# Top-k attention: the product that marks scores under the second threshold moves from VectorE to GpSimd

### What does this kernel compute?

```python
scores = jnp.einsum('bhqd,bhkd->bhqk', q, k) / HEAD_DIM ** 0.5      # B=2, H=16, S=512, Sk=516
scores = jnp.where(_causal_mask(S, Sk)[None, None], NEG_INF, scores)
topk_vals, topk_idx = jax.lax.top_k(scores, K)                      # K=64
masked = jnp.full_like(scores, NEG_INF).at[bi, hi, si, topk_idx].set(topk_vals)
attn = jax.nn.softmax(masked, axis=-1)
out = jnp.einsum('bhqk,bhkd->bhqd', attn, v)
return out.transpose(0, 2, 1, 3).reshape(B, S, LATENT) @ Wo + bo
```

### Which lines change?

ScalarE's third count already writes the signs: +1 under the threshold, -1 over it. GpSimd multiplies them with the scores into `below`, and VectorE takes its candidates from that; VectorE's own compare and multiply is gone. The second threshold is kept positive. The search for candidates now follows the third count, so the pipeline is one group deeper, with one more buffer of scores and of third counts.

```diff
-YR, ER = 5, 4
+YR, ER = 6, 4
+LEAST = 1.0e-20
-        c2 = sb("c2", [P, 2, GH])
+        c2 = sb("c2", [P, 3, GH])
-        LAG = 4
+        LAG = 5
@@ count (ScalarE)
-                if g >= 2:
+                if done is s_c2:
+                    if g >= 3:
+                        act.wait_ge(s_rank, g - 2)
+                    if g:
+                        act.wait_ge(s_z, g * GH)
+                elif g >= 2:
                     act.wait_ge(used, g - 1)
@@ secant (GpSimd)
                     pool.wait_ge(s_c2, (g - 1) * GH)
-                    pool.wait_ge(s_m16, (g - 1) * GH)
-                pool.tensor_tensor(thr2[:, q, :], thr1[:, q, :], step, ALU.subtract).then_inc(s_thr2, 1)
+                link(pool.tensor_tensor(thr2[:, q, :], thr1[:, q, :], step, ALU.subtract))
+                pool.tensor_scalar(thr2[:, q, :], thr2[:, q, :], LEAST, None, ALU.max).then_inc(s_thr2, 1)
+
+            def turn_above(g):
+
+                if g:
+                    pool.wait_ge(s_m16, g * GH)
+                for u in range(GH):
+                    pool.wait_ge(s_c2, g * GH + u + 1)
+                    pool.tensor_tensor(below[:, u, 0:width(g)], junk[:, 2, u, 0:width(g)], y[:, g % YR, u, 0:width(g)],
+                                       ALU.mult).then_inc(s_z, 1)
@@ GpSimd's steps, after secant(k - 1) and newton(k)
-                    if mine(b, k - 3):
-                        negate(k - 3)
-                        if few_keys(k - 3):
-                            spare_few(k - 3)
+                    if mine(b, k - LAG + 1):
+                        negate(k - LAG + 1)
+                        if few_keys(k - LAG + 1):
+                            spare_few(k - LAG + 1)
+                    if mine(b, k - 2):
+                        turn_above(k - 2)
@@ largest_below (VectorE)
                 if stage == 0:
-                    dve.wait_ge(s_thr2, g + 1)
                     if g >= 2:
                         dve.wait_ge(s_rank, g - 1)
-                    if g:
-                        dve.wait_ge(s_m16, g * GH)
                 for u in range(GH):
-                    yu, z = y[:, g % YR, u, 0:width(g)], below[:, u, 0:width(g)]
-                    if stage:
-                        dve.wait_ge(s_low, (g * 3 + stage - 1) * GH + u + 1)
+                    z = below[:, u, 0:width(g)]
                     if stage == 0:
-                        dve.scalar_tensor_tensor(z, yu, thr2[:, q, u:u + 1], yu, ALU.is_lt,
-                                                 ALU.mult).then_inc(s_low, 1)
-                    elif stage == 1:
+                        dve.wait_ge(s_z, g * GH + u + 1)
                         dve.max(m16[:, q, u, 0:8], z).then_inc(s_low, 1)
-                    elif stage == 2:
+                        continue
+                    dve.wait_ge(s_low, (g * 2 + stage - 1) * GH + u + 1)
+                    if stage == 1:
                         dve.match_replace(z, m16[:, q, u, 0:8], z, SENT).then_inc(s_low, 1)
                     else:
                         dve.max(m16[:, q, u, 8:16], z).then_inc(s_m16, 1)
@@ VectorE's steps
-                        if u == 2 and mine(b, k - 2):
-                            for stage in range(3):
-                                largest_below(k - 2, stage)
+                        if u == 2 and mine(b, k - 3):
+                            for stage in range(2):
+                                largest_below(k - 3, stage)
                         if mine(b, k + 1):
                             take_scores(k + 1, u)
-                        if mine(b, k - 3):
-                            find_rank(k - 3, u)
-                    if mine(b, k - 2):
-                        largest_below(k - 2, 3)
+                        if mine(b, k - LAG + 1):
+                            find_rank(k - LAG + 1, u)
+                    if mine(b, k - 3):
+                        largest_below(k - 3, 2)
```

More of the change, by code:

```diff
@@ L1062, in attention @@
         s_low = sem("low")
+        s_z = sem("z")
         s_few = sem("few")
@@ L1375, in count @@
                                    bias=bias(u), scale=-1.0,
-                                   accum_out=out[:, g % 2, u:u + 1]).then_inc(done, 1)
+                                   accum_out=out[:, g % (3 if done is s_c2 else 2), u:u + 1]).then_inc(done, 1)
             def exponents(g):
@@ L1608, in find_rank @@
                     ins = dve.tensor_tensor(place[:, :, :], rank[:, t, :].unsqueeze(1).to_broadcast(shape),
-                                            c2[:, q, :].unsqueeze(2).to_broadcast(shape), ALU.is_equal)
+                                            c2[:, g % 3, :].unsqueeze(2).to_broadcast(shape), ALU.is_equal)
                     signal(ins)
```

### Where does the old version spend its time?

One profiled execution on the slowest core, in us unless ns is written; L12 is line 12 of the kernel. 1 busy time (PEld: TensorE's weight loads), 2 busy tenths in 40 slices (PEclk: granted clock), 3 DMA queues, 4 the chain that ended last, 5 costly groups with the idle time before them and its releaser, 6 DMA issues. The chain is left out here.

```text
span 1085.3 us, 14074 instructions
## 1 busy us (share of the span) xinstructions
PE 805.2 (74%) x4348; PEld 507.2 (47%) x4348; DVE 660.2 (61%) x2220; ACT 433.3 (40%) x1239; POOL 229.4 (21%) x718
## 2 busy tenths in 40 slices
PE   1867878599998763778748779518878777599998
PEld 0345445444646451545425446405555444445646
DVE  1646446454442348888889841588997995453442
ACT  0422322132230237663636633555675753222230
POOL 1024023100000125332414400341343551000000
PEclk9969879699999885655657689755675768899999
DMA  8000000000000000000000000000000000000000
GB/s 297 0 1 1 1 1 0 1 0 1 1 0 1 1 3 1 2 2 2 2 1 2 2 2 3 1 1 2 2 2 2 2 2 2 1 1 0 20 1 19
DMA packets 7113, 10.37 MB, mean 10 GB/s; under 512 B 1216, under 2 KB 5952, under 8 KB 7008
## 3 DMA queue, kind: packets, MB, share of 16 engines
q1 hardware_dynamic: 7008, 9.23, 2.5%
HBM read 8.13 MB, written 1.05 MB: 8 GB/s over the span
## 5 line engine op out<-in xcount | busy, mean ns | idle before, releaser
L1374 ACT ACTIVATE a_junk<-a_y,a_thr 128x516 bf16<-128x516 f32 (+3 forms) x384 | 210.9, 553 | 13.8 <-POOL a_thr L1464 9.8
L1388 ACT ACTIVATE a_prT<-ps 128x256 f32<-128x256 f32 (+3 forms) x128 | 53.4, 432 | 126.6 <-PE ps L1253 126.3
L1243 PE MATMUL ps<-a_qT,a_kT 32*128 32x128 f32 x640 | 77.3, 390 | 26.7 <-ACT a_prT L1388 26.6
L908 DVE TENSOR_TENSOR f_part<-f_aT,f_wT 128x512 f32<-128x512 f32 x64 | 41.3, 687 | 81.7 <-ACT f_wT L820 44.4
L810 ACT ACTIVATE f_aT<-ps,cols 128x512 f32<-128x512 f32 x64 | 44.0, 687 | 106.9 <-PE ps L738 94.6
L1573 DVE TENSOR_SCALAR_CACHE_REDUCE a_y<-ps,a_shift 128x260 f32<-128x260 f32 (+3 forms) x128 | 68.8, 550 | 27.7 <-PE ps L1202 12.6
L1194 PE MATMUL ps<-a_kT,a_qT 32*128 32x260 f32 (+3 forms) x256 | 56.8, 720 | 37.9 <-DVE a_y L1573 28.5
L1243 PEld LDWEIGHTS ps<-a_qT,a_kT 32*128 32x128 f32 x640 | 61.3, 271 | 44.8 <-ACT a_prT L1388 38.9
L1374 ACT ACTIVATION_READ_ACCUMULATOR a_junk<-a_y,a_thr 128x1 f32 x384 | 72.8, 190 | 0.0
L767 PE MATMUL ps<-w2a,f_mixT 128*128 128x256 f32 x256 | 64.1, 408 | 5.0 <-DVE f_t2T L919 5.0
L736 PE MATMUL ps<-xnT,w 128*128 128x512 f32 x128 | 64.2, 626 | 4.5 <-ACT f_tmT L803 4.5
(11 more groups left out here) (269 smaller groups left out, 1603.5 us busy)
## 6 DMA issues: line engine op xcount, KB each, us to landing
w2a<-in_w2a SPq DMA_DIRECT2D x1, 1536.0 KB, 13.9
w_in<-in_w_in SPq DMA_DIRECT2D x1, 1288.0 KB, 8.8
x<-in_x SPq DMA_DIRECT2D x1, 1024.0 KB, 5.4
w<-in_w SPq DMA_DIRECT2D x1, 1024.0 KB, 11.3
out<-x SPq DMA_DIRECT2D x8, 128.0 KB, 1.7
w_out<-in_w_out SPq DMA_DIRECT2D x1, 512.0 KB, 9.8
b1l<-in_b1l SPq DMA_DIRECT2D x1, 512.0 KB, 11.9
wq<-in_wq SPq DMA_DIRECT2D x1, 512.0 KB, 9.0
```

The costliest lines, as they stand in the source:

```text
L1243: pe.matmul(ps[:, TB[u % 2], j * P:(j + 1) * P], kT[own, half, j * P:(j + 1) * P], qT[own, mq, t * P:(t + 1) * P], start=(j == 0), stop=Fa ...
L1374: act.activation(junk[:, n, u, 0:width(g)], y[:, g % YR, u, 0:width(g)], ACT.Sign, bias=bias(u), scale=-1.0, accum_out=out[:, g % 2, u:u + ...
L1388: act.activation(prT[:, u, 0:(t + 1) * P], ps[:, TB[u % 2], 0:(t + 1) * P], ACT.Exp).then_inc(s_pT, 1)
```

### What were the times without the change?

| what | us |
|---|---|
| median of three runs (lowest, highest) | 1084.2 (1084.01, 1085.83) |
| the profiled execution: its time, its span | 1086.99, 1085.3 |
| score loop of batch 0, 396 to 640 us: busy PE, DVE, ACT, POOL | 160.7, 203.8, 137.5, 87.0 of 244 |
| between the loops, 640 to 690 us: busy PE, DVE, ACT, POOL | 43.2, 13.4, 15.7, 1.6 of 50 |
| score loop of batch 1, 690 to 925 us: busy PE, DVE, ACT, POOL | 158.8, 192.6, 139.5, 88.9 of 235 |

### What did the forecast say?

The prediction took the attention's two score loops to go largely at VectorE's pace, about 13 us per four-head group. Removing 62 us, less 15 for stalls and 6 for depth, saves 41: 1043 us, range 1024 to 1068.

### Did it help?

Run time went up by 1.7%.

The changed kernel takes 1103.0 us in the median of four runs (1100.7 to 1107.7), against 1085.0 us before in the same series: a ratio of 1.0172, with a 95% interval of 1.0140 to 1.0204. The interval lies clear of 1: it is slower. The profiled execution took 1100.7 us; its span is 1098.6 us, 13.3 us more than the span before.

The account below looks back on a forecast made before the run.

Parts of the forecast that it names:

- the sum: Whole kernel: 62 us off VectorE, less 15 for stalls and 6 for the deeper pipeline, 41 us saved.
- VectorE loses 62.4 us: Attention's two score loops: removing VectorE's compare-and-multiply frees 62.4 us on the path, nearly 2 us a group.
- 128 times 548 ns: Score loops: count and time of VectorE's removed compare-and-multiply, given as 62.4 us in all.
- GpSimd has room: Score loops: GpSimd, waiting 195 us for second counts, can take 128 products at 0.7 us, 90 us in all.
- the 0.52 us that the prediction read: GpSimd's 128x4 products took 0.52 us beside VectorE's removed operation, 0.20 otherwise; that slowdown was to go.
- the step that the prediction looked at: A wide step: third count ends some 15 us in; chain some 13 us where VectorE alone would need 11.7.
- 15 us for stalls: Score loops: candidates now need ScalarE's third count, behind exponents that wait for TensorE; 15 us charged.
- 6 us for the deeper pipeline: Each batch's end: third count, product and candidates follow one another, about 3 us for each of two batches.
- Waiting for the third count: Score loops: VectorE's candidates now need ScalarE's third count, the ground for the 15 us of stalls.
- The way to the other side: Score loops: products slowed 2.6 times to 7.5 us a group delay thresholds and counts; about 1100 us; slower 0.08.

### Why was the prediction wrong?

The prediction was 1043 us, faster; the kernel took 1103.0 us against 1085.0. The main cause is a collision that the sum did not have: 80 of VectorE's 128 masks in `choose` run at the same time as GpSimd's wide products, 77 of these end less than 0.3 us after a product does, and the masks grew from 41.1 to 79.1 us. With the products of sign and score written to a tile that nobody reads the kernel took 1089.9 us; with them left out, so that VectorE searched unmarked scores in as many instructions, 1061.5 us. In a kernel that still did the old compare on VectorE, adding such unread products made 1134.1 us out of 1096.0. By these medians the 60 us between forecast and result are 18.5 us that the kernel without products lies over the forecast, 28.3 that the unread products add by their collision (23 between runs at the same granted clock, 0.788), and 13.2 that come when VectorE also has to wait for the products.

Step by step:

- **VectorE loses 62.4 us.** The instructions are gone, but VectorE's busy time fell by 10.9 us only. Masks (+38.0), the small mask tail (+4.4) and the picked candidates (+5.2) took 47.6 us back. This is the step that failed: the sum asked what GpSimd's work would cost GpSimd, and put at nothing what it would cost the VectorE operations that run beside it. (The 128 times 548 ns that the prediction names make 70.1 us; the instructions overlap a little, and 62.4 us of busy time was the right term.)
- **GpSimd has room, at an estimated 0.7 us a product.** Right in kind: a product took 841 ns on average, and GpSimd was still idle 97.9 us ahead of them. Its small operations did lose their slowdown, but the 0.52 us that the prediction read was the longest of its line, which took 223 ns on average before and 198 after.
- **The products' place in time.** It could have been read before: a product follows the third count, and in the step that the prediction looked at the third count ran from 782.85 to 785.25 us, the masks from 784.46 to 785.61. With the products held until the masks were made, the kernel took 1082.6 us with the masks at 41.1 us; the products then met two small two-operand VectorE operations, which grew to 46.9 us from 18.2 before the change.
- **A sign in the trace before.** The mask took 484 ns at 516 columns and 284 ns at 132, about half a nanosecond a column; the removed compare took 748 and 350 ns, about one nanosecond a column. The mask was the one wide VectorE operation of the loop at the double rate. The Trainium skill (SBUF — State Buffer, Who interferes with whom) names a `tensor_scalar` in a two-port mode, and an operation with two SBUF inputs, as what shares a port pair with GpSimd, which one instruction holds to its end. The traces agree: masks and two-operand operations were held (a 128x60 product 576 ns instead of 217 in the run with the products moved), while 23 MAX8 searches and 7 reads of scores that overlapped a product were not (541 and 674 ns on average, 533 and 675 for their widths before).
- **15 us for stalls and 6 us for the deeper pipeline.** The starts of the two batches cost 9.5 us instead of 6. What the stalls cost depends on the run. Without any products VectorE's busy time fell by 59.2 us (660.2 to 601.0). The profiled run of that kernel, its fastest, had a span 39.1 us shorter than before, so 20.1 us were lost on the way, close to the 21 of the sum; VectorE waited 33.4 us in it for the flags from TensorE, which tell whether a group needs `general`, and 16.9 before, which is 16.5 of them. By the medians the kernel gained 23 us, and some 36 were lost; how these divide was not separated. Even so 1061.5 us lies in the range of 1024 to 1068; the collision and the waiting for products put the kernel outside it.
- **Waiting for the third count.** With the same product formed by VectorE the kernel took 1086.1 us and did not wait for the signs at all. That dependence was not the trouble; what the products cost beyond the collision is, in the traces (8.7 us apart), nearly all the start of the two batches, a little over 4 us each, where the first candidates wait for the first products.
- **The way to the other side, about 1100 us by slow GpSimd products of 7.5 us a group.** The time came by luck, the mechanism did not: the products took 103.8 us for 32 groups, 3.2 us a group, and ScalarE's wait for thresholds grew only from 9.8 to 13.5 us. It was VectorE that was held.

What stays open: no run kept the products clear of masks, place and picked in VectorE's old order. The one that kept them clear needed another order, which by itself cost over 20 us (1126.6 us), and gave 1105.9 us. The granted TensorE clock was also lower after the change (0.773 in the profiled execution, 0.785 before); whether that is a cause of part of the 18 us or a consequence of TensorE's longer waits was not separated.

### What carries over to other kernels?

Before work goes from VectorE to GpSimd, list the VectorE operations that will run beside it, and price those that run at the double rate or read two SBUF tiles as if they took as long as the GpSimd instruction they meet (here masks that met a product took 844 ns, a product 841). An unread copy of the GpSimd work, added to the kernel, shows this price by itself. And time taken off a busy engine is not time off the kernel: here 59 us off VectorE, with nothing in their place, gave 23 in the median.

### What was not expected of the hardware?

- A VectorE operation with small operands can be held for most of a wide GpSimd product. With the products moved behind the masks, the 128x60 product went from 217 to 576 ns on average. In the change the 128x16 one took 1.04 us on average in the five steps in which it met a product, and 0.18 in the other 27.
- The hold works both ways, unequally. Beside the removed compare a 128x4 operation of GpSimd took 0.52 us in one step, 0.20 in others. In the change GpSimd's products over 516 columns took 1283 ns where they met a mask and 1176 where they did not, while the masks that met a product took 844 ns instead of 374.
